# Attention on PE: the place of a later tile's V product, before or behind the product of probabilities and V

**Profiler page.** How to read it: one execution, slowest core, us unless ns; L and a number is a source line. 1 busy time by engine, 2 the same in 40 slices (tenths; PEclk the granted TensorE clock), 3 DMA queues, 4 the chain that set the end, 5 groups by cost and what they waited for, 6 DMA issues and landing times. The chain is left out here.

```text
span 1231.0 us, 23191 instructions
## 1 busy us (share of the span) xinstructions
PE 1128.8 (92%) x8019; PEld 628.6 (51%) x8110; DVE 932.5 (76%) x982; ACT 903.4 (73%) x2164; POOL 952.6 (77%) x507
## 2 busy tenths in 40 slices
PE   5899999999999785899999997997899999997995
PEld 2444545545454432566666665332556666665442
DVE  3799999999999983878878884345778888775255
ACT  1988898898988831778888887422678888888443
POOL 1799999999999972999999995001999999996601
PEclk8899999999999896999999999998999999999998
DMA  5431412213132103111100100000111101100002
GB/s 177 145 104 44 145 52 94 103 43 126 54 104 86 52 0 79 29 26 25 26 21 19 26 21 10 9 0 2 27 27 25 26 17 24 26 21 10 1 1 68
DMA packets 41722, 58.27 MB, mean 47 GB/s; under 512 B 7386, under 2 KB 28612, under 8 KB 41668
## 3 DMA queue, kind: packets, MB, share of 16 engines
q1 hardware_dynamic: 41668, 57.57, 15.7%
HBM read 40.51 MB, written 2.36 MB: 35 GB/s over the span
## 5 line engine op out<-in xcount | busy, mean ns | idle before, releaser
L1230 DVE TENSOR_TENSOR_SCAN hb<-dA,pB 128x1024 f32<-128x1024 f32 x128 | 290.6, 2282 | 11.8 <-PE pB L530 6.5
L1557 POOL TENSOR_TENSOR hb<-hb,csb 128x1024 f32<-128x1024 f32 x104 | 244.2, 2362 | 16.0 <-DVE hb L1230 15.9
L1590 POOL TENSOR_TENSOR qk<-t 128x1024 f32<-128x1024 f32 x64 | 151.4, 2365 | 115.0 <-DVE t L1353 115.0
L549 PE MATMUL pY<-hb,ident 128*128 128x512 f32 x464 | 222.0, 597 | 4.2 <-POOL hb L1555 4.1
L1108 ACT ACTIVATE P<-P,rn 128x128 f32<-128x128 f32 x512 | 198.0, 391 | 0.0
L1597 POOL TENSOR_TENSOR rn<-floored,minus_half 128x16 f32<-128x16 f32 x64 | 190.6, 2978 | 0.0
L935 ACT ACTIVATE dA<-delta,nA 128x510 f32<-128x510 f32 x256 | 164.3, 708 | 24.0 <-DVE hb L1230 20.7
L1610 POOL TENSOR_TENSOR P<-P,rs 128x1024 f32<-128x1024 f32 x64 | 121.4, 1897 | 32.1 <-DVE rs L1380 32.1
L685 PE MATMUL pA<-wqkv,hT 128*128 128x512 f32 x256 | 128.0, 624 | 18.4 <-ACT qk_sq L1081 11.9
L549 PEld LDWEIGHTS pY<-hb,ident 128*128 128x128 f32 x464 | 84.5, 191 | 82.5 <-issue 69.8
L1350 DVE TENSOR_TENSOR t<-pA,tc 128x1024 f32<-128x1024 f32 x64 | 78.1, 1221 | 50.2 <-PE pA L685 50.1
(11 more groups left out here) (167 smaller groups left out, 2472.5 us busy)
## 6 DMA issues: line engine op xcount, KB each, us to landing
csb<-c_rows SPq DMA_DIRECT2D x64, 512.0 KB, 3.8
Vm<-V SPq DMA_DIRECT2D x64, 128.0 KB, 2.3
hT<-xT SPq DMA_DIRECT2D x64, 64.0 KB, 1.8
xin<-in_L_attn_x SPq DMA_DIRECT2D x8, 256.0 KB, 4.3
x0T<-xT SPq DMA_DIRECT2D x2, 1024.0 KB, 11.5
out<-rows SPq DMA_DIRECT2D x8, 256.0 KB, 3.6
wqkv<-in_L_ffn_wqkv SPq DMA_DIRECT2D x2, 768.0 KB
w1f<-in_L_ffn_w SPq DMA_DIRECT2D x2, 341.0 KB
```

The source lines that it names most:

```text
L549: mm = nc.tensor.matmul(pY[:, q // NG, :], ident[:], hb[HB[q]][:, k, :], start=False, stop=(q % NG == NG - 1 and k == states - 1), skip_gr ...
L1230: nc.vector.tensor_tensor_scan(hb[HB[q]][:].rearrange("p k t -> p (k t)"), dA[q % NDA][:].rearrange("p k s t -> p (k s t)"), pB[:, q % 2]. ...
L1557: nc.gpsimd.tensor_tensor(state[:], state[:], csb[:, q % NG], ALU.mult).then_inc(hc_done, 1)
L1590: nc.gpsimd.tensor_tensor(qk[j][:], t1[j % 2][:], t2[j % 2][:], ALU.add).then_inc(A["qk_rotated"], 1)
```

**Old kernel.**

| what | value |
|---|---|
| median of 3 runs | 1232.02 us (1230.98 to 1232.39) |
| the profiled execution: its time, its span | 1232.75 us, 1231.0 us |
| PE busy | 1128.8 us (92%) |
| DVE busy | 932.5 us (76%) |
| ACT busy | 903.4 us (73%) |
| POOL busy | 952.6 us (77%) |
| 600 to 680 us (attention, layer 0): busy of 80 us | PE 79.32, DVE 65.00, ACT 69.12, POOL 76.67 |
| the same stretch: granted PE clock | 1.00 |
| 980 to 1060 us (attention, layer 1): busy of 80 us | PE 79.31, DVE 64.39, ACT 66.90, POOL 76.11 |

**Reference program.**

```python
q, k, v = split(shift_token(x) @ wqkv)          # 8 heads of 64
q = l2norm(q) * q_scale ; k = l2norm(k) * k_scale
q, k = rotary_xpos(q, k)
sim  = einsum('bhwid,bhwjd->bhwij', 8 * q, look_around(k))
attn = softmax(where(mask, -max, sim))
out  = einsum('bhwij,bhwjd->bhwid', attn, look_around(v))
x = x + out @ wo
x = x + gated_gelu_ffn(layernorm(shift_token(x)))
```

**Modification.** In the attention step of PE, `mix` of tile t is issued ahead of `v_rows` of tile t+4 and no longer behind it. The order on the other engines, the waits, the buffers and the operations are as they were.

```diff
                         n, k = tile_at(i, j, 2)
                         if at(n):
                             sims(n, k)
+                        if at(i):
+                            mix(i, j)
                         n, k = tile_at(i, j, 4)
                         if at(n):
                             v_rows(n, k)
-                        if at(i):
-                            mix(i, j)
                         n, k = tile_at(i, j, 3)
                         if at(n):
                             turn_qk(n, k)
```

**Forecast.** The prediction took PE to bound attention away from its ends, in a ring with nearly full ScalarE. Twelve pairs at 1.9 us made 23 us, 1232 + 23 = 1255, lowered to 1254 us for absorbed waits; range 1245 to 1261 us.

**After the run.** Change in run time: +1.7%.

The changed kernel takes 1252.25 us (median of 4 runs, 1250.94 to 1254.55) against 1232.2 us (now of 4 runs as well): ratio 1.0167, 95% interval 1.0149 to 1.0184, 20 us slower. The profiled execution took 1254.55 us, its span is 1252.8 us. In what follows "the product" is that of the probabilities and V (`mix`), and "the V product" is the one that makes V of a later tile (`v_rows`).

The account below looks back on a forecast made before the run.

Parts of the forecast that it names:

- PE bounds the stage, and ScalarE is so near that the two form a ring: Attention away from its ends: PE bounds with gaps of a tenth, ScalarE nearly as full, each waiting for the other's results.
- A tile loses about the distance between the end of its scores and the end of the copy: Attention tiles: distances of 0.99, 0.18 and 0.70 us give losses of 0.9, 0.25 and 0.75 us; first tile nothing.
- the assumed 0.05 us: Handovers between engines in the attention tiles: 0.05 us allowed for each when turning distances into losses.
- 1.9 us a pair: Attention, one pair of sequences: the claimed losses of its four tiles together, 1.9 us.
- ScalarE can't catch up: ScalarE in attention: its copies wait for the turning of q and k, which moves back with V; the loss stays.
- Pair 0 is paced by GpSimd and loses nothing: First pair of each layer: GpSimd already sets about the longer tile time, so no loss is counted there.
- Twelve pairs count: Six pairs in each of two layers: 12 x 1.9 = 23 us, 1255 us, lowered to 1254 for waits absorbed elsewhere.
- The way to no loss: ScalarE's output copy, released about 1 us earlier, lets PT be ready at the scores' end: 1232 us; chance of same 0.05.

**Why the prediction was right, and which of its terms were off.**

The forecast was 1254 us (1245 to 1261) for a measured 1252.25. **The main cause is that the V product (`v_rows`, V of a later tile) no longer fills PE's wait for ScalarE's copy of the turned probabilities. From one turning of q and k, ScalarE's way (copy of q and k, eight exponentials, copy of the probabilities) is 0.92, 0.11 and 0.63 us longer than PE's way to the end of the scores in the second, third and fourth tile. The V product of 1.05 us used to cover that on PE's side. It now stands behind the product of probabilities and V (`mix`, in what follows "the product") and ahead of the next turning, where it delays both engines alike, and PE idles.** Per pair of sequences that costs 1.45 us (34.46 to 35.91), 14.5 us over the five undisturbed pairs of both layers. With the probabilities' product left directly behind the scores, but V's product moved behind the turning of q and k and ScalarE's copy of V moved to fit, a pair took 34.25 us and the kernel 1235.4 us. The mechanism was forecast rightly; that the total came within 2 us is in part luck, as the last steps show.

Step by step:

- *PE bounds the stage, and ScalarE is so near that the two form a ring.* Borne out: before, PE was busy 104.06 of 105 us; after, 98.95, and the chain runs through ScalarE's exponentials. The Trainium skill, "Perfetto Trace Analysis", section "Optimization Strategy", says to take the gaps on the bounding engine and find the semaphore behind each. The trace after the change agrees: this names the copy of the probabilities, with 1.16 us of idling in the second tile. Before the change PE had next to no gap, and the danger was to be read from ScalarE's copy ending behind PE's scores.
- *A tile loses about the distance between the end of its scores and the end of the copy: 0.9, 0.25 and 0.75 us in the second, third and fourth tile, nothing in the first.* Measured 0.91, 0.08, 0.61 and -0.15. The order of the tiles is right, and the runs with V behind in single tiles show it: 35.38 us a pair with the second alone (+0.92), 35.08 with the fourth alone (+0.62), 34.40 with the first and third (-0.06). The sizes of the other tiles are off by about 0.15 us, for one reason: the product, V and the turning of q and k take PE 2.96 us in the new order and took 3.11 in the old one (1.13 + 0.96 + 0.87 after; V first with 1.05, then 1.13 + 0.93 before), so the same instructions in another order are 0.15 us shorter. Why is open. The second tile came out right by luck: there the product starts 0.24 us behind the end of the copy and not the assumed 0.05 us, which made up for it. The term "1.9 us a pair" was 1.45.
- *ScalarE can't catch up, since its copies wait for the turning, which moves back with V.* Borne out: ScalarE waits 6.8 us for V's product and 4.3 us for the turning in the 139 us from 560 to 699 us of the slower kernel. But that wait is not the cause by itself: with V behind in the first and third tile ScalarE waited for V 8 times, 3.0 us in all, and the kernel lost nothing (1230.4 us).
- *Pair 0 is paced by GpSimd and loses nothing.* Right: 8.23 to 8.25 us a tile before and 8.23 to 8.24 after.
- *Twelve pairs count, 12 x 1.9 = 23 us, with 1 us taken off for waits that another engine absorbs.* This sum missed twice, and the errors in part offset each other: 12 x 1.45 is 17.4 us, and the attention of both layers took 21.1 us more. No run shows the 1 us that was taken off. The term per pair was too large by 0.45 us, and the end of each layer was taken to be like any other pair. The product ahead of the last V product of a layer comes after 1.93 us in which PE idles; in the changed kernel PE's granted clock then fell to 0.50, and that V product took 2.01 in place of 1.05 us. With that one V product of each layer put back ahead of the product, the kernel took 1245.7 us, 6.5 us less than the changed one. By the profiled executions 2.3 us a layer of that is the stretch itself, and up to 1.6 us more is the last tile of the layer, which ran at full clock in that run.
- *The way to no loss, ScalarE running ahead because its output copy is released earlier.* Its wait for that output did shrink, from 13.5 to 5.7 us in the same stretch, but 6.8 us of new wait for V stood behind it in ScalarE's own order, and the copy of the probabilities ended as far behind the scores as before (0.92, 0.11 and 0.63 us).

**What to carry to other kernels.**

Before moving independent work behind a consumer, look up when the consumer's last input lands and not whether the engine shows a gap: a filler hides the wait, and the loss to expect in each tile is (end of the input's copy) minus (end of the work ahead); here that was right to within 0.15 us a tile. Then ask what stands behind the new place. A filler is free where it runs while the other engine works. Where that engine waits for what comes behind it, it delays both and covers nothing, and the wait that it used to cover comes to light: here four V products of 1.05 us a pair cost nothing behind the turning of q and k (34.25 us a pair against 34.46), and 1.45 us ahead of it, once the product had been moved in front of them.

**What the runs showed of the hardware.**

The same idle gap of PE was followed by a lower clock in one kernel and not in another. Ahead of the product of the last tile but one PE idled 2.72 us in the kernel before and in the one with V behind in the second tile only; timelines of the two:

```profile
766.41 0.49 PE L764 MATMUL pE<-PT,V 128*64 128x64 f32 x4 [2.72 <-ACT PT L1090]
```

```profile
771.31 0.34 PE L764 MATMUL pE<-PT,V 128*64 128x64 f32 x4 [2.72 <-ACT PT L1093]
```

Stretches behind it, in the same order of kernels:

```profile
766.00:768.00 2.00, 1.59 (x29) 1.59 (x31) 0.00 (x0) 0.89 (x2) 1.67 (x1) 0.57 0.00 0
768.00:770.00 2.00, 2.00 (x12) 1.11 (x9) 0.00 (x0) 0.58 (x1) 0.00 (x0) 0.57 0.00 0
```

```profile
772.00:774.00 2.00, 2.00 (x21) 1.22 (x18) 0.00 (x0) 0.98 (x2) 0.57 (x1) 1.00 0.00 0
```

The granted clock averages 0.57 in one (most of the stretch at the lower level, 1.2 GHz) and 1.00 in the other (2.4 GHz), and the last tile takes 7.97 and 6.49 us. A shorter gap, the 1.93 us in the changed kernel, was followed by a stretch at 0.50. So about 1.5 us a layer of the differences between these kernels goes with whether the clock fell behind the gap, and that is in part why the effects of the three partial changes don't add up to the whole in the medians while they do per pair. What decides whether it falls is not shown. The Trainium skill, "TensorE: Matmul & The Clock Gate", Part 1, says that the clock follows how busy the array has been, looked at in a rhythm that doesn't start with the kernel, so that the moment of the switch varies. The two traces agree with it; no run here shifted the gap alone.
